# Thirty row products moved into the last round of TensorE's loop, the last group's rows spread by VectorE, and filler products rearranged in the layers

## The chip, the cores and the metric

The kernel runs on all 8 cores of one Trainium2 chip. The metric is the device time of the slowest core, in microseconds. Each core works on its own rows of the picture; no data passes between the cores during the run.

## The reference

The input `x` is (1, 16, 2048, 2048) in float32. Four layers follow each other, each `x = x + conv(group_norm(x))`, where the group norm has 8 groups of 2 channels, and `conv` is a sum of 15 linear maps of a 2048 x 2048 picture that commute with permutations:

```python
for i, blocks in enumerate(PARTITIONS):          # 15 set partitions of (in0, in1, out0, out1)
    Yi = _basis_apply(X, weights[i], blocks, eye_n, ones_n)   # identity, transpose, row/column/diagonal
    Y = Yi if Y is None else Y + Yi                           # sums, spread back, times a 16x16 matrix
return Y + jnp.sum(bias)
x = x + _L0_conv_ref(_gn(x), L0_conv_weights, L0_conv_bias)   # and L1, L2, L3
```

Each map takes the picture, its transpose, its row sums, column sums, diagonal, trace or total, so all four layers together are one map of the input: a 16 x 16 mix of `x` and of its transpose, plus a term for each row, each column and the diagonal. What the norms need are second moments of the input and of its row and column sums.

## The kernel before, in words

**The loop.** Each core reads the whole picture once in 256 tiles of 1032 KB (`early<-band`), 8 tiles to a round ("octet"), 32 rounds. TensorE has a hardware loop over the rounds (line 1061). For each tile it waits for the landing (line 1012), tells the others (`landed`, line 1014), and multiplies 32 chunks of the tile (line 1020) into four PSUM banks that hold the sums of one round. VectorE reduces the same tile (line 837), GpSimd adds those sums into `col_sum` (line 668). At the end of a round ScalarE copies the four banks to `stage` (line 743), and GpSimd copies one column of it, the row sums, to `row_sum` (line 581) and adds the rest to `gram_all` (line 597). In the first two rounds TensorE also transposes a part of the tiles that is kept on the chip for the end.

**The row features.** `spread` is `row_sum` times a constant pattern. Its columns fall into 32 groups (16 blocks `b` by two halves); `by_rows(b, half)` is one float32 product for a group, which the trace shows as two matmul records. ScalarE builds `spread` for rounds 0 to 29 in round 31 (line 767, `spread_early`), GpSimd builds it for rounds 30 and 31 after the loop (line 588, `spread_late`). TensorE does 30 groups behind the loop, a product for the diagonal's mean (line 1095), and then the last 2 groups, behind which stands `from_pe` 1. VectorE then has the features at lines 879 to 887.

**The layers.** From the features come an 80 x 80 covariance (line 1115) and then four short steps, one for each layer, in which TensorE, VectorE and ScalarE hand small tiles to each other (lines 915 to 941 on VectorE, 1128 to 1163 on TensorE). Between them TensorE runs filler products whose result is never read, `spin(count)`, bf16 with 384 columns (line 1078). After the last layer come the coefficients, the column and row terms (lines 1167 to 1191), and then the strips.

**The strips.** 32 steps write the result: TensorE mixes a strip (line 1218, 8 matmul records a step), VectorE adds the terms (line 972), ScalarE's queue issues the stores. Eleven of the 16 units (2 MB each) are read again from memory, five come from what was kept.

Every engine has its own instruction stream, written in the order of the code; semaphores tie them together. Each DMA queue runs in the order of its issues.

Of the kernel before, what the change touches and what calls it, by code (L numbers as in the profile page):

```python
# [30 lines left out]
BLK = 128  # L31
PAIR = 2 * CH
SUB = 4
RANGE = 64
WROWS = 2
WIDE = PAIR * WROWS
# [12 lines left out]
KEPT_UNITS = 5  # L49
DIA_OCTET = 1  # L50
PLACE_FROM = 8
BY_STRIP = 4
BY_HALF = 2
EDGE_STEP = 12
# [242 lines left out]
def build(nc, n, ins, outs, where):  # L297
# [47 lines left out]
    with ctx:  # L345
# [3 lines left out]
        def sem(name):  # L349
            return ctx.enter_context(nc.semaphore(name))  # L350
# [100 lines left out]
        def staged_by(q):  # L451

            return BANKS * (q + 1)
# [45 lines left out]
        landed, bank_done, bank_free = sem("landed"), sem("bank_done"), sem("bank_free")  # L499
        far_masked, far_summed, far_added = sem("far_masked"), sem("far_summed"), sem("far_added")  # L500
        gram_staged, gram_added, rows_added = sem("gram_staged"), sem("gram_added"), sem("rows_added")
        spread_early, spread_late = sem("spread_early"), sem("spread_late")
        rs_done, ones_done = sem("rs_done"), sem("ones_done")
        matrices_in, biases_in = sem("matrices_in"), sem("biases_in")
        mean_cleared, warm_cleared = sem("mean_cleared"), sem("warm_cleared")
# [60 lines left out]
        def _(pool):  # L566
# [7 lines left out]
            def add_octet(q):  # L574

                got = stage[:, q % 2].rearrange("p (m e) w -> p m e w", e=2)
                total = gram_all.rearrange("p (m e) w -> p m e w", e=2)
                pool.wait_ge(gram_staged, staged_by(q))
                rows = row_sum[:, q * REGIONS:(q + 1) * REGIONS].rearrange("p (m e) -> p m e", e=2)
                for e in range(2):  # L580
                    last = nc.gpsimd.tensor_copy(rows[:, :, e], got[:, :, e, 0 if e else WIDE])
                last.then_inc(rows_added, 1)
                if q == octets - 1:

                    pool.wait_ge(rows_added, octets)
                    pool.wait_ge(matrices_in, 1)
                    for h in range(WROWS):
                        last = nc.gpsimd.tensor_tensor(
                            spread[:, h, late], row_sum[:, late].unsqueeze(2).to_broadcast([BLK, late_octets * REGIONS, COLS]),
                            c("v_sub")[:, COLS * h:COLS * h + COLS].unsqueeze(1).to_broadcast([BLK, late_octets * REGIONS, COLS]),  # L590
                            ALU.mult)
                    last.then_inc(spread_late, 1)
                    return
                if q:
                    pool.wait_ge(gram_added, q)
                for e in range(2):
                    last = nc.gpsimd.tensor_tensor(total[:, :, e], total[:, :, e], got[:, :, e, e:e + WIDE], ALU.add)  # L597
                last.then_inc(gram_added, 1)
# [222 lines left out]
        def _(dve):  # L821
# [51 lines left out]
                    link(nc.vector.memset(m80[:, :, :], 0.0))  # L873
                    link(nc.vector.memset(mean_row[:, :], 0.0))

            dve.wait_ge(matrices_in, 1)
            dve.wait_ge(dia_mean, 1)
            own_dia = f1[:, :, 2 * CH:3 * CH]
            tt(own_dia, own_dia, ps[:, 1, 0:CH].unsqueeze(1).to_broadcast([BLK, nb, CH]), ALU.subtract)
# [126 lines left out]
        def _(pe):  # L1006
# [47 lines left out]
            pe.wait_ge(const_in, 16)  # L1054


            pe.nop().then_inc(turn_free, 1)
            pe.nop().then_inc(bank_free, BANKS)
            with pe.register("octet") as octet:
                pe.reg_mov(octet, 0)  # L1060
                with pe.Fori(0, octets):
                    for i in range(OCTET):
                        take(i)
                        with pe.If_lt(octet, turn_octets):
                            pe.wait_ge(turn_free, 1)
                            pe.nop().then_inc(turn_free, -1)
                            turn(i, range(turned_banks[1]))
                            with pe.If_lt(octet, 1):
                                turn(i, range(turned_banks[1], turned_banks[0]))
                        tile_by_banks(i)  # L1070
                    pe.reg_add(octet, octet, 1)

            moving = const[:, 0:192].bitcast(mybir.dt.bfloat16)

            def spin(count, bank=7):

                for _ in range(count):
                    mm(ps[:, bank, BLK:512], moving[:, 0:BLK], moving, start=True, stop=True)  # L1078

            def by_rows(b, half):  # L1080
                first = b // 2 * 2 * per_block + half * per_block
                return mm(ps[64 * half:64 * half + 64, 0, b * PAIR:(b + 1) * PAIR],  # L1082
                          spread[:, b % 2, first:first + per_block].rearrange("p g l -> p (g l)"), c("pair"),
                          start=True, stop=True)

            one = ident[0:1, 0:1]
            pe.wait_ge(strip_kept, kept_tiles)
            pe.wait_ge(spread_early, 1)
            last_rows = [(b, half) for half in range(2) for b in range(nb)
                         if (b // 2 * 2 + half) * per_block == late.start]  # L1090
            for b in range(nb):
                for half in range(2):
                    if (b, half) not in last_rows:
                        by_rows(b, half)
            mm(ps[:, 1, 0:CH], c("mean"), feat_sum[:, 2 * CH:], start=True, stop=True).then_inc(dia_mean, 1)
            pe.wait_ge(spread_late, 1)
            for b, half in last_rows:
                last = by_rows(b, half)
            last.then_inc(from_pe, 1)
# [28 lines left out]
            for layer in range(LAYERS):  # L1128
                ready = 4 * layer + 4
                pe.wait_ge(to_pe, ready - 1 if layer else ready)  # L1130
                mm(ps[0:ROWS, 1, 0:FEATS], state_t[:, :], phi[:, :], start=True, stop=True).then_inc(phi_out, 1)  # L1131
                if layer:
                    pe.wait_ge(to_pe, ready)
                else:
                    pe.wait_ge(mean_copied, 1)
                mm(ps[0:ROWS, 0, 0:1], c("centre"), state[:, FEATS:], start=True, stop=True).then_inc(from_pe, 1)
                if layer == 0:
                    pe.wait_ge(gram_staged, staged_by(octets - 1))
                if layer == LAYERS - 1:
                    pe.wait_ge(f2_done, term_banks)  # L1140
                    for k in range(layer):
                        mm(ps[0:1, 6, 0:ROWS], normed[:, FEATS + k:FEATS + k + 1], step_mean[:, k], start=k == 0, stop=False)
                spin(4, 7)
                pe.wait_ge(to_pe, ready + 1)
                mm(ps[0:ROWS, 2, 0:1], c("energy"), col[:, 2:3], start=True, stop=False)  # L1145
                mm(ps[0:ROWS, 2, 0:1], c("energy_mean"), col[:, 1:2], start=False, stop=True).then_inc(from_pe, 1)
                if layer:
                    spin(7, 7)
                else:
                    for b in range(term_banks * BANK // BLK):  # L1150
                        last = nc.tensor.transpose(ps[0:FEATS, 4 + b * BLK // BANK, b * BLK % BANK:b * BLK % BANK + BLK],
                                                   f1[:, b], ident)
                    last.then_inc(f2_ready, 1)
                pe.wait_ge(to_pe, ready + 2)
                mean_col = normed[:, FEATS + layer:FEATS + layer + 1]
                mm(ps[0:FEATS, 0, 256:256 + ROWS], normed[0:ROWS, 0:FEATS], step_m[0:ROWS, layer],  # L1156
                   start=True, stop=True).then_inc(from_pe, 1)
                if layer < LAYERS - 1:
                    mm(ps[0:ROWS, 3, 0:FEATS], step_m[0:ROWS, layer], normed[0:ROWS, 0:FEATS], start=True, stop=True)
                    mm(ps[0:ROWS, 3, FEATS:FEATS + 1], step_mean[:, layer], mean_col, start=True,  # L1160
                       stop=True).then_inc(from_pe, 1)
                else:
                    mm(ps[0:1, 6, 0:ROWS], mean_col, step_mean[:, layer], start=False, stop=True).then_inc(from_pe, 1)
            pe_in = 4 * LAYERS + 3
            spin(4, 7)
            pe.wait_ge(to_pe, pe_in)
            mm(ps[0:1, 2, 0:CH], m_col[:, :], state_t[:, P_], start=True, stop=True)
            mm(ps[:, 0, 0:CH], c("spread_p"), state_t[:, P_], start=True, stop=False)
            mm(ps[:, 0, 0:CH], c("spread_q"), state_t[:, Q_], start=False, stop=True)
            mm(ps[:, 0, CH:PAIR], c("spread_p"), state_t[:, P_], start=True, stop=False)  # L1170
            mm(ps[:, 0, CH:PAIR], c("spread_nq"), state_t[:, Q_], start=False, stop=True).then_inc(from_pe, 1)
            spin(3)
            by_sub = f2.rearrange("f (g a) -> f g a", a=SUB)

            def col_terms(b):
# [93 lines left out]
```

## Time and profile before

| what | value |
|---|---|
| times of three runs | 1010.3, 1012.98 (median), 1014.43 us |
| the profiled execution's own time | 1011.82 us |
| its span, slowest core (core 5) | 1010.0 us |
| spans of the 8 cores | 1001.8 to 1010.0 us |
| TensorE, VectorE, GpSimd, ScalarE busy | 75%, 75%, 50%, 8% of the span |
| mean DMA rate | 326 GB/s |

The span runs from the first to the last instruction of the slowest core; 1.8 us of the profiled time lie around it. A matmul's end is modelled, so neighbouring matmul records overlap by some 0.15 us. A float32 product is two load and two matmul records.

### The profile page before, as it was taken

The page shows a single profiled execution, that of the slowest core. Times are in us where ns is not written, and L with a number is a line of the kernel's source. Part 1 is how long each engine was busy: PE and PEld are TensorE (multiplying, and loading weights), DVE is VectorE, ACT ScalarE, POOL GpSimd, SP SyncE. Part 2 cuts the span into 40 slices and gives each one's busy share as a digit, 9 for nine tenths or more (in the row PEclk, how much of TensorE's full clock was granted, in tenths as well). Part 3 has the DMA queues.
Part 4 walks back from the last instruction along what each step waited for, and adds up shares of the span by engine and source line. Part 5 has one row for each costly group of instructions (what it writes and reads, how often), then busy time and mean ns, then how long its engine had stood idle before and what let it go on. Part 6 is the DMA issues. An engine that isn't in the chain of part 4 may idle for free. (4 is left out here: it accounts for less than half of the span.)

```text
span 1010.0 us, 38339 instructions; the slowest of 8 cores (1001.8 to 1010.0 us)
## 1 busy us (share of the span) xinstructions
PE 754.8 (75%) x17198; PEld 640.0 (63%) x17198; DVE 753.1 (75%) x451; ACT 85.6 (8%) x216; POOL 500.0 (50%) x917
## 2 busy tenths in 40 slices
PE   9997667667777777777767676777676778999990
PEld 6897666667666666666667666666666666544440
DVE  2698877777888888787877787878787885476760
ACT  3420000000000000000000000000000012100000
POOL 2188877854655465545654665465546562000000
PEclk9999999999999999999999999999999999999995
DMA  9999999999999999999999999999999999499998
GB/s 275 326 329 335 329 332 331 330 331 332 332 335 335 332 329 331 329 334 334 334 330 333 330 333 334 331 333 334 332 333 327 333 337 337 160 308 309 365 353 324
DMA packets 42755, 329.43 MB, mean 326 GB/s; under 512 B 4866, under 2 KB 5250, under 8 KB 6114
## 3 DMA queue, kind: packets, MB, share of 16 engines
q1 hardware_dynamic: 39024, 295.00, 85.7%
q10 hardware_dynamic: 3698, 34.07, 9.8%
q14 instruction: 23, 0.19, 0.1%
q8 instruction: 10, 0.16, 0.1%
HBM read 295.35 MB, written 33.70 MB: 326 GB/s over the span
## 5 line engine op out<-in xcount | busy, mean ns | idle before, releaser
L1020 PE MATMUL ps<-early 128*64 128x65 f32 x16384 | 579.4, 228 | 223.2 <-PEq L1013 177.5
L837 DVE TENSOR_REDUCE ring_own<-early 128x64 f32<-128x2048 f32 x256 | 582.2, 2286 | 174.5 <-PEq L1014 170.2
L1020 PEld LDWEIGHTS ps<-early 128*64 128x64 f32 x16384 | 544.5, 142 | 258.6 <-issue 258.4
L668 POOL TENSOR_TENSOR col_sum<-col_sum,ring_own 64x64 f32<-64x64 f32 (+7 forms) x544 | 167.4, 308 | 281.8 <-DVE ring_own L837 250.9
L610 POOL TENSOR_TENSOR ring_own<-early,const 32x1024 f32<-32x1024 f32 x64 | 185.4, 2914 | 24.7 <-PEq L1014 10.9
L743 ACT ACTIVATE stage<-ps 128x260 f32<-128x260 f32 x128 | 49.7, 388 | 715.7 <-PE ps L1020 704.5
L846 DVE TENSOR_REDUCE far_sum<-ring_own 32x64 f32<-32x2048 f32 x32 | 72.9, 2277 | 3.3 <-POOL ring_own L610 2.6
L597 POOL TENSOR_TENSOR shared<-shared,stage 128x512 f32<-128x512 f32 x62 | 72.6, 1192 | 0.0
L1218 PE MATMUL ps<-ring_own,mixer 128*128 128x512 f32 x96 | 43.3, 612 | 0.4 <-DVE ring_own L972 0.4
L972 DVE SCALAR_TENSOR_TENSOR ring_own<-ps,row_sum,stage 128x1024 f32<-128x1024 f32 x24 | 29.7, 1280 | 14.4 <-PE ps L1218 14.4
L1218 PE MATMUL ps<-early,mixer 128*128 128x512 f32 x80 | 35.0, 594 | 0.0
L1218 PE MATMUL ps<-ring_own,kept_mixer 128*128 128x512 f32 x80 | 34.5, 592 | 0.0
L1218 PEld LDWEIGHTS ps<-ring_own,mixer 128*128 128x128 f32 x96 | 18.7, 196 | 24.2 <-issue 23.6
L972 DVE SCALAR_TENSOR_TENSOR ring_own<-ps,row_sum,ring_own 128x1024 f32<-128x1024 f32 x20 | 24.8, 1279 | 10.8 <-PE ps L1218 10.8
L972 DVE SCALAR_TENSOR_TENSOR early<-ps,row_sum,stage 128x1024 f32<-128x1024 f32 x20 | 24.9, 1281 | 10.4 <-PE ps L1218 10.4
L1218 PEld LDWEIGHTS ps<-ring_own,kept_mixer 128*128 128x128 f32 x80 | 15.2, 190 | 19.1 <-issue 18.9
L1218 PEld LDWEIGHTS ps<-early,mixer 128*128 128x128 f32 x80 | 15.0, 190 | 18.3 <-issue 18.3
L716 ACT ACTIVATE ring_own<-ps 128x512 f32<-128x512 f32 (+1 forms) x40 | 20.6, 581 | 41.8 <-PE ps L1045 41.8
L1045 PE MATMUL ps<-const,early 128*128 128x128 f32 x160 | 21.1, 278 | 2.4 <-issue 1.5
L1045 PEld LDWEIGHTS ps<-const,early 128*128 128x128 f32 x160 | 17.2, 141 | 4.2 <-issue 3.3
L644 POOL TENSOR_SCALAR ring_own<-ring_own,const 96x64 f32<-96x64 f32 x33 | 14.5, 440 | 3.2
L1053 PE MATMUL ps<-ring_own 128*128 128x384 bf16 x54 | 11.5, 386 | 1.1 <-DVE ring_own L830 1.1
(173 smaller groups left out, 176.2 us busy)
## 6 DMA issues: line engine op xcount, KB each, us to landing
early<-band SPq DMA_DIRECT2D x256, 1032.0 KB, 22.0
strips_out<-ring_own ACTq DMA_DIRECT2D x7, 2048.0 KB, 27.8
ring_own<-strips_in SPq DMA_DIRECT2D x6, 2048.0 KB, 17.3
early<-strips_in SPq DMA_DIRECT2D x5, 2048.0 KB, 26.8
strips_out<-ring_own ACTq DMA_DIRECT2D x8, 1024.0 KB, 17.4
strips_out<-early ACTq DMA_DIRECT2D x4, 2048.0 KB, 29.1
strips_out<-early ACTq DMA_DIRECT2D x4, 512.0 KB, 2.8
const<-const_f SPq DMA_DIRECT2D x1, 838.5 KB, 7.9
```

The lines of the kernel that those rows point to most:

```text
L597: last = nc.gpsimd.tensor_tensor(total[:, :, e], total[:, :, e], got[:, :, e, e:e + WIDE], ALU.add)
L610: last = nc.gpsimd.tensor_tensor(to[:, odd], got[:, :, :, odd], mask[:, :, odd].unsqueeze(1).to_broadcast([HALF, WIDE, EIGHTS, COLS]), ALU ...
L644: link(nc.gpsimd.tensor_scalar(part_w, wt[:, k], by[:, i:i + 1], None, ALU.mult))
L668: last = nc.gpsimd.tensor_tensor(to, to, part_sum[lo:hi, t % sums, h:end], ALU.add)
L716: last = nc.scalar.activation(kept(g, 4, lo + i * BLK, BLK - lo), got[:, :, lo:], ACT.Copy)
L743: nc.scalar.activation(by_bank[:, b], regions[:, b], ACT.Copy).then_inc(gram_staged, 1)
L837: nc.vector.tensor_reduce(part_sum[:, t % sums].rearrange("p h c -> p c h"), rows_of(s, e), AX.XYZ, ALU.add).then_inc(summed, 1)
L846: nc.vector.tensor_reduce(far_sum[lo:lo + HALF].rearrange("p h c -> p c h"), far_rows[lo:lo + HALF].rearrange("p (o w i) -> p w o i", o=2, ...
L972: return nc.vector.scalar_tensor_tensor(strip_buf(p // 2, p % 2)[:, k * n // 2:(k + 1) * n // 2].rearrange("p (b w) -> p b w", w=BANK), ps ...
L1020: last = mm(regions[lane:lane + WIDE, m // BANK_REGIONS, m % BANK_REGIONS], chunk(i // 2, i % 2, k, False), chunk(i // 2, i % 2, k, True), ...
L1045: last = nc.tensor.transpose(turned_groups(b)[:, k], four_rows(i // 2, i % 2, 4 * b + k), ident)
L1218: last = mm(ps[:, first + b, 0:BANK], kept_mixer[:, :] if u in kept_units else mix, buf[:, b * BANK:(b + 1) * BANK], start=True, stop=True)
```

## The change

The 30 groups' products, which stood behind the loop, stand in the loop's body behind tile 3 of a round, under a condition that holds in the last round only. GpSimd spreads round 30's rows in round 31 (it still copies that round's sums to `row_sum`), and no longer copies or spreads those of round 31: VectorE makes that part of `spread` straight from `stage` by four small products, behind the loop and ahead of the diagonal's. In the layers 2 and 4 shorter fillers of 128 columns are added at two places, three layers each; ahead of the last coefficients 2 of 4 fillers go, and the 3 behind them.

```diff
+ROWS_AFTER = 3
...
                 pool.wait_ge(gram_staged, staged_by(q))
+                if q == octets - 1:
+                    return
                 rows = row_sum[:, q * REGIONS:(q + 1) * REGIONS].rearrange("p (m e) -> p m e", e=2)
...
-                if q == octets - 1:
-
-                    pool.wait_ge(rows_added, octets)
+                if q == late_range:
+
+                    pool.wait_ge(rows_added, q + 1)
                     pool.wait_ge(matrices_in, 1)
+                    own_rows = slice(q * REGIONS, (q + 1) * REGIONS)
                     for h in range(WROWS):
                         last = nc.gpsimd.tensor_tensor(
-                            spread[:, h, late], row_sum[:, late].unsqueeze(2).to_broadcast([BLK, late_octets * REGIONS, COLS]),
+                            spread[:, h, own_rows], row_sum[:, own_rows].unsqueeze(2).to_broadcast([BLK, REGIONS, COLS]),
...
                     last.then_inc(spread_late, 1)
-                    return
...
-            dve.wait_ge(matrices_in, 1)
+            dve.wait_ge(gram_staged, staged_by(octets - 1))
+            got = stage[:, (octets - 1) % 2].rearrange("p (m e) w -> p m e w", e=2)
+            to = spread[:, :, (octets - 1) * REGIONS:, :].rearrange("p h (m e) l -> p h m e l", e=2)
+            for h in range(WROWS):
+                for e in range(2):
+                    last = tt(to[:, h, :, e], got[:, :, e, 0 if e else WIDE].unsqueeze(2).to_broadcast([BLK, REGIONS // 2, COLS]),
+                              c("v_sub")[:, COLS * h:COLS * h + COLS].unsqueeze(1).to_broadcast([BLK, REGIONS // 2, COLS]),
+                              ALU.mult)
+            last.then_inc(spread_last, 1)
             dve.wait_ge(dia_mean, 1)
...
                         tile_by_banks(i)
+                        if i == ROWS_AFTER:
+                            with pe.If_eq(octet, octets - 1):
+                                pe.wait_ge(strip_kept, kept_tiles)
+                                pe.wait_ge(spread_early, 1)
+                                for b in range(nb):
+                                    for half in range(2):
+                                        if (b, half) not in last_rows:
+                                            by_rows(b, half)
...
+            def short_spin(count):
+
+                for _ in range(count):
+                    mm(ps[:, 7, 384:512], moving[:, 0:BLK], moving[:, 0:BLK], start=True, stop=True)
...
             pe.wait_ge(strip_kept, kept_tiles)
-            pe.wait_ge(spread_early, 1)
...
-            for b in range(nb):
-                for half in range(2):
-                    if (b, half) not in last_rows:
-                        by_rows(b, half)
             mm(ps[:, 1, 0:CH], c("mean"), feat_sum[:, 2 * CH:], start=True, stop=True).then_inc(dia_mean, 1)
             pe.wait_ge(spread_late, 1)
+            pe.wait_ge(spread_last, 1)
             for b, half in last_rows:
...
                 if layer:
                     spin(7, 7)
+                    short_spin(4)
...
                     mm(ps[0:ROWS, 3, FEATS:FEATS + 1], step_mean[:, layer], mean_col, start=True,
                        stop=True).then_inc(from_pe, 1)
+                    short_spin(2)
...
-            spin(4, 7)
+            spin(2, 7)
             pe.wait_ge(to_pe, pe_in)
...
-            spin(3)
```

TensorE's stream in the changed kernel, the middle of the loop's body: L1031 are a tile's chunks, L1056 the transposes of the first rounds, L1070 the row products.

```order
L1031 MATMUL ps<-early 64x65 x32
L1091 COMPARE_AND_BRANCH
L1070 MATMUL ps<-const,ring_own 64x32 x30
L1091 UNCONDITIONAL_BRANCH
L1083 COMPARE_AND_BRANCH
```

And its stream before, from the last tile of the body to the features (L1061 is the loop's branch back):

```order
L1061 COMPARE_AND_BRANCH
L1082 MATMUL ps<-const,ring_own 64x32 x30
L1095 MATMUL ps<-feat_sum,const 128x16
L1082 MATMUL ps<-const,ring_own 64x32 x2
L1105 MATMUL ps<-dia_in 16x16 x16
L1107 MATMUL ps<-ring_own 32x32 x8
```

The 30 products stood behind the loop's last branch; now they stand in its body, in front of tile 4's wait, and in all other rounds they are jumped over.

VectorE's stream in the changed kernel, from the last tile's reduction (L840) to the features; the row L884 is new:

```order
L840 TENSOR_REDUCE ring_own<-early 128x32x2 x4
L884 TENSOR_TENSOR ring_own<-stage,const 128x8x2 x4
L890 TENSOR_TENSOR shared<-shared,ps 128x16x16
L894 SCALAR_TENSOR_TENSOR shared<-col_sum,ps 128x16x16
L896 SCALAR_TENSOR_TENSOR shared<-col_sum,ps 128x16x16
```

The four new products stand ahead of the diagonal's subtraction, which was VectorE's first operation behind the loop.

GpSimd's stream before, from the last addition of column sums (L668) to the end; L581 and L588 are the copies and the spreading:

```order
L668 TENSOR_TENSOR col_sum<-col_sum,ring_own 32x64
L581 COPY row_sum<-stage 128x8 x2
L588 TENSOR_TENSOR ring_own<-row_sum,const 128x64 x2
L691 TENSOR_TENSOR shared<-stage 128x512
L694 TENSOR_TENSOR shared<-shared 128x256
```

The same place in the changed kernel:

```order
L671 TENSOR_TENSOR col_sum<-col_sum,ring_own 32x64
L694 TENSOR_TENSOR shared<-stage 128x512
L697 TENSOR_TENSOR shared<-shared 128x256
```

Copies and spreading are gone from behind the loop; a spreading of half the size stands earlier, in round 31.

## Rows read from the trace of the kernel before

**Rows 1.** The cores: span and mean granted TensorE clock.

```profile
core 5: 1010.0 us, clock 0.980
```

**Rows 2.** Stretches: engines' busy time, then TensorE's clock, DMA share, GB/s.

```profile
800.00:837.00 37.00, 26.36 (x768) 24.83 (x765) 30.00 (x14) 5.49 (x12) 22.72 (x43) 1.00 0.98 336
864.00:870.00 6.00, 6.00 (x40) 3.46 (x39) 1.50 (x9) 1.73 (x4) 0.00 (x0) 1.00 0.13 55
900.00:911.00 11.00, 11.00 (x27) 4.84 (x26) 7.43 (x6) 0.00 (x0) 0.00 (x0) 1.00 1.00 305
985.00:1010.00 25.00, 0.00 (x0) 0.00 (x0) 1.93 (x2) 0.00 (x0) 0.00 (x0) 0.59 0.89 324
```

**Rows 3.** Waits, whole span: us in total, times, longest.

```profile
PE ps L1020 <- PEq L1013: 177.5, 170, 2.2
```

**Rows 4.** Timeline of TensorE, tiles 3 to 7 of the last round.

```profile
821.18 2.23 PE L1020 MATMUL ps<-early 128*64 128x65 f32 x64 [0.74 <-PEq L1013]
824.24 2.25 PE L1020 MATMUL ps<-early 128*64 128x65 f32 x64 [0.83 <-PEq L1013]
827.64 2.25 PE L1020 MATMUL ps<-early 128*64 128x65 f32 x64 [1.15 <-PEq L1013]
831.21 2.25 PE L1020 MATMUL ps<-early 128*64 128x65 f32 x64 [1.32 <-PEq L1013]
834.53 2.23 PE L1020 MATMUL ps<-early 128*64 128x65 f32 x64 [1.08 <-PEq L1013]
```

**Rows 5.** The chain that ended last, behind the loop: start, us, what.

```profile
836.76 1.83 PE ps L1082 x60
838.59 0.34 PE ps L1095 x2
839.02 0.30 DVE shared L879
839.38 0.42 DVE shared L883
```

**Rows 6.** Timeline of ScalarE, GpSimd, TensorE and VectorE, the operations at the change.

```profile
836.81 0.39 ACT L743 ACTIVATE stage<-ps 128x260 f32<-128x260 f32 x1
836.64 0.71 POOL L668 TENSOR_TENSOR col_sum<-col_sum,ring_own 96x64 f32<-96x64 f32 x2 [2.62 <-DVE ring_own L837]
838.85 0.42 PE L1082 MATMUL ps<-const,ring_own 128*64 128x32 f32 x4
843.97 0.17 DVE L908 TENSOR_TENSOR rs<-gram_own 128x16 f32<-128x16 f32 x1
844.07 0.17 DVE L909 TENSOR_TENSOR rs<-gram_own 128x16 f32<-128x16 f32 x1
```

**Rows 7.** Timeline of TensorE in the second layer, where the short fillers go.

```profile
855.04 0.27 PE L1160 MATMUL ps<-normed,step_mean 97*96 97x1 f32 x2
855.39 0.40 PE L1131 MATMUL ps<-phi,state_t 80*96 80x80 f32 x2
856.91 1.30 PE L1078 MATMUL ps<-const 128*128 128x384 bf16 x7
858.51 0.39 PE L1156 MATMUL ps<-step_m,normed 96*80 96x96 f32 x2 [0.30 <-DVE normed L933]
```

**Rows 8.** The chain at the fillers that are removed.

```profile
863.54 0.76 PE ps L1078 x4
865.42 0.50 PE ps L1078 x3
```

**Rows 9.** VectorE's timeline beside them.

```profile
863.32 0.25 DVE L935 TENSOR_TENSOR state_t<-state_t,ps 80x96 f32<-80x96 f32 x1 [0.48 <-PE ps L1156]
864.40 0.22 DVE L949 COPY coef_t<-coef 80x128 f32<-80x128 f32 x1
```

**Rows 10.** TensorE's instruction fetches: whole span, 0 to 60 us, 837 to 1010 us.

```profile
q8 instruction: 10, 0.16, 0.1%
q8 instruction: 5, 0.08, 0.5%
q8 instruction: 5, 0.08, 0.2%
```

**Rows 11.** Timeline of TensorE in the first round, a stop without a releaser.

```profile
37.31 1.52 PE L1045 MATMUL ps<-const,early 128*128 128x128 f32 x12 [1.53 <-issue]
```

More of the change, by code:

```diff
@@ L501, in build @@
         gram_staged, gram_added, rows_added = sem("gram_staged"), sem("gram_added"), sem("rows_added")
-        spread_early, spread_late = sem("spread_early"), sem("spread_late")
+        spread_early, spread_late, spread_last = sem("spread_early"), sem("spread_late"), sem("spread_last")
         rs_done, ones_done = sem("rs_done"), sem("ones_done")
@@ L582, in add_octet @@
                 last.then_inc(rows_added, 1)
-                if q == octets - 1:
-                    pool.wait_ge(rows_added, octets)
+                if q == late_range:
+                    pool.wait_ge(rows_added, q + 1)
                     pool.wait_ge(matrices_in, 1)
+                    own_rows = slice(q * REGIONS, (q + 1) * REGIONS)
                     for h in range(WROWS):
                         last = nc.gpsimd.tensor_tensor(
-                            spread[:, h, late], row_sum[:, late].unsqueeze(2).to_broadcast([BLK, late_octets * REGIONS, COLS]),
-                            c("v_sub")[:, COLS * h:COLS * h + COLS].unsqueeze(1).to_broadcast([BLK, late_octets * REGIONS, COLS]),
+                            spread[:, h, own_rows], row_sum[:, own_rows].unsqueeze(2).to_broadcast([BLK, REGIONS, COLS]),
+                            c("v_sub")[:, COLS * h:COLS * h + COLS].unsqueeze(1).to_broadcast([BLK, REGIONS, COLS]),
                             ALU.mult)
                     last.then_inc(spread_late, 1)
-                    return
                 if q:
@@ L1054, in _, with by_rows @@
             pe.wait_ge(const_in, 16)
+            def by_rows(b, half):
+                first = b // 2 * 2 * per_block + half * per_block
+                return mm(ps[64 * half:64 * half + 64, 0, b * PAIR:(b + 1) * PAIR],
+                          spread[:, b % 2, first:first + per_block].rearrange("p g l -> p (g l)"), c("pair"),
+                          start=True, stop=True)
+            last_rows = [(b, half) for half in range(2) for b in range(nb)
+                         if (b // 2 * 2 + half) * per_block == late.start]
             pe.nop().then_inc(turn_free, 1)
@@ L1078, in spin @@
                     mm(ps[:, bank, BLK:512], moving[:, 0:BLK], moving, start=True, stop=True)
[L1080 to L1084, printed above, removed]
             one = ident[0:1, 0:1]
             pe.wait_ge(strip_kept, kept_tiles)
-            pe.wait_ge(spread_early, 1)
-            last_rows = [(b, half) for half in range(2) for b in range(nb)
-                         if (b // 2 * 2 + half) * per_block == late.start]
-            for b in range(nb):
-                for half in range(2):
-                    if (b, half) not in last_rows:
-                        by_rows(b, half)
             mm(ps[:, 1, 0:CH], c("mean"), feat_sum[:, 2 * CH:], start=True, stop=True).then_inc(dia_mean, 1)
             pe.wait_ge(spread_late, 1)
+            pe.wait_ge(spread_last, 1)
             for b, half in last_rows:
```

## The prediction

> **What bounds the kernel now.** I read the cores first: core 5 is the slowest, with a granted clock of 0.98 [rows 1]. Then the stretches. In the loop (800 to 837 us) TensorE is busy for 26.4 of 37 us and VectorE for 30.0, while the DMA share is 0.98 at 336 GB/s [rows 2]: the loop runs at the pace of its loads. The waits say the same, 177.5 us in 170 waits of the chunks for a tile to land [rows 3]. Between 837 and 870 us the picture turns: by 864 to 870 us the DMA engines carry 55 GB/s [rows 2], since all buffers are full and no result exists yet. This stretch is a serial chain of small steps, and each microsecond on it moves the first store. From 900 us the DMA share is 1.00 again, with TensorE busy for all of 11 us [rows 2]: strips are computed as fast as TensorE can and stored as fast as DMA can. The last 25 us hold no matmul and 324 GB/s of stores [rows 2], a backlog. Either way the end hangs on when the first strip starts: matmuls and stores both shift with it. So a microsecond taken from the chain between 836.76 and the first strip is worth one at the end, and a microsecond of TensorE in the loop is worth nothing while it fits between two landings.
>
> **The change, part by part.**
>
> *The 30 products leave the chain.* They take 1.83 us of it, from 836.76 to 838.59, with the mean's product (0.34) and VectorE's line 879 behind them; line 883, the first that needs all groups, starts at 839.38 [rows 5]. What is late next? The last two groups, since they need round 31's sums. Behind the loop's end ScalarE's last copy runs from 836.81 to 837.20 [rows 6]. VectorE's four products follow. No row shows this operation (128 x 16 elements out of `stage`, with a broadcast pattern); the nearest are lines 908 and 909, 128 x 16, 0.17 us each and 0.10 apart [rows 6], so four take 3 x 0.10 + 0.17 = 0.47 us, from 837.24 to 837.71. Nothing else queues in front of them: the last reduction ends before, and the new wait holds up only line 879, which is needed no earlier than line 883. TensorE's last two groups take 0.42 us [rows 6], from 837.75 to 838.17. Line 879 (0.30 on the chain [rows 5]) runs beside them on VectorE, to about 838.0. `col_sum` is complete at 837.35 [rows 6], so it isn't late either. Line 883 starts at about 838.21 instead of 839.38: **1.17 us** gained. The four products could be dearer, up to 0.39 us each as ScalarE's copy of 128 x 260 (sum 1.56 us, gain 0.1), or cheaper, 0.10 each with no tail (gain 1.24). I take the first value, as the shape of lines 908 and 909 is nearly the same.
>
> *The 30 products enter the loop.* They start when tile 3 of the last round ends, at 823.4, and take some 2.0 us, to about 825.5. Tile 4 had started at 824.24 and now starts 1.2 us late; ahead of tiles 5, 6 and 7 TensorE was idle for 1.15, 1.32 and 1.08 us [rows 4], 3.55 in all, so it is back on time with tile 5 or 6, and the loop ends at 836.76 as before. Cost 0. The cover is 3.5 us of late start at tile 4 in place of 1.2; beyond it each microsecond is lost. The announcement of tile 4 stands behind the products too, so VectorE's reduction of it comes up to 1.2 us later; VectorE is 30.0 of 37 us busy here, 7 us of cover. `spread_early` was built just after round 30, a dozen microseconds earlier. The loads in flight don't depend on it, and the strips' loads, whose slots come free up to 1.2 us later, end before DMA runs empty anyway.
>
> *The branch.* Each of the 32 rounds has one more compare and branch. TensorE stands idle about 1 us ahead of each tile for its landing [rows 3, 4], so the sum takes nothing for it. The Trainium skill's page "Advanced Engine Details and Errata", section "Control Flow Timing", gives about 108 ns for a compare-and-branch; by that and with no cover it would be an estimated 3.5 us, and the sum would turn from a gain into a loss. No row here shows a branch by itself, but each tile already has one and none is visible on the chain.
>
> *GpSimd.* A smaller spreading (0.3 to 0.6 us) enters round 31, where it is 22.7 of 37 us busy [rows 2]; two copies and a spreading leave the tail. Its last product, `gram_total`, comes earlier and wasn't waited for. 0.
>
> *Fillers removed.* The 4 ahead of the coefficients hold the chain for 0.76 us [rows 8], though `state_t`, what they bridge, is there at 863.57 [rows 9], as good as when they start. Two fewer: 0.38 us gained. The 3 behind hold it for 0.50 us [rows 8]; what comes after needs `coef_t`, ready at 864.62 [rows 9], before even the earlier end. All 0.50 are gained: together **0.88 us**, with 0.7 as the lower end, if some 0.2 of wait shows up in their place.
>
> *Short fillers added.* The nearest row is 1.30 us for 7 fillers of 384 columns, the last of them ending 0.30 us before the next product [rows 7]. The spacing of one is about 0.16 to 0.19 us, and a short one has a third of the columns: between 0.055 and 0.16 us. Four in the pause take 0.22 to 0.64, and the pause is 0.30 plus the 0.15 by which modelled ends reach too far. Two go between line 1160 and line 1131, which start 0.35 us apart with two records between [rows 7]: 0.11 to 0.32 against some 0.2. At the low price they are hidden, at the high one they cost 0.2 + 0.1 us in each of three layers, 0.9. As bf16 products run at their column count elsewhere here, I take **0.1 us** in all.
>
> **The sum.** 1.17 + 0.88 - 0.1 = 1.95 us. The profiled execution took 1011.82 us (span 1010.0 and 1.8 around it) and would take 1009.9. The median shown is 1012.98, 1.2 above it, so the forecast on that basis is 1012.98 - 1.95 = **1011.0 us**. Half a per cent, 5 us, is about what a measurement of this kernel can tell from no change; the forecast is a gain that lies inside it. With both ends of the unknowns the change gives 0.1 + 0.7 - 0.9 = -0.1 to 1.24 + 0.88 = 2.1 us.
>
> **Rivals.**
>
> *The chain gets no shorter.* The wait for the 30 products turns into one for VectorE's products and for TensorE to restart behind them, and short fillers eat what is left: the low end above, 1013.1 us. For it speaks that the new link ScalarE, VectorE, TensorE, VectorE has three handovers; against it, that handovers take 0.04 us in the chain. 12%.
>
> *The granted clock falls in the layers (the slower side).* The 30 products kept TensorE busy from 836.76 to 838.59; now it works for about 0.8 us of the first 1.4 behind the loop, and 5 long fillers go. If the clock goes from 2.4 to 1.2 GHz in a layer, TensorE's share of it counts twice. That share is 2.1 us of the 3.9 between two starts of line 1131, added up from the chain, so one layer costs at most 2.1 us and eats the gain; with four, 8.4 - 1.95 puts the time at 1019.4. It decides when more than one layer is hit, and it is a loss beyond 0.5% with more than three. Against it: in the loop TensorE pauses for 0.7 to 1.3 us ahead of each tile and stands at 1.00 [rows 2, 4], as it does to 870 us. 6%.
>
> *The loop's code no longer stays on the engine.* TensorE's queue fetched 10 blocks of 16 KB in the whole span, 5 before 60 us and 5 from 837 us on, none in the 31 rounds between [rows 10]. So the body, 1,590 instructions, is held. It grows by some 125, 8%. Behind the loop 5 blocks served about 1,250 instructions, 250 a block, so the body goes from 6.4 blocks to 6.9. Should a round need one block more than is held, each round would fetch 7: 31 x 7 x 16 KB = 3.5 MB, at 336 GB/s 10.4 us more, 1021.4 in all, and far more if the stops of the first round (1.53 us [rows 11]) outgrew the 1.0 us a tile that is free. The Trainium skill, "Runtime: NRT & Kernel Launch", section "Instruction fetch mechanics", says both that only two cache lines exist, so that a taken branch out of them forces a fetch, and that TensorE has 128 KiB. By the first, the loop before would fetch in every round; the trace disagrees with it, 0 fetches from 60 to 837 us. By the second the larger body still fits. 4%.
>
> *Something outside this account* makes it faster by over 0.5%: 4%.
>
> **The numbers.** Forecast 74%, 1010.5 to 1012.0 on the median's basis; its scatter is that of three runs, 1010.3 to 1014.4, some 2 us either way. The range 1007.0 to 1015.0 holds the forecast, the first rival and their scatter; it leaves out the clock's fall in two or more layers, the code, and the outside case. Faster by over 0.5%: 0.05. Slower: 0.09, from the clock and the code. Within 0.5%: 0.86.
>
> **What the profile after would show.** The row products (64 records, 60 of them between tiles 3 and 4 of the last round) with tile 5 or 6 back on its landing; the loop's end where it was; four VectorE products of 0.1 to 0.2 us; the subtraction of line 883 about 1.45 us behind the loop's end, before 2.6; the chain from there to the first strip 0.8 us shorter (before, 839.38 to 869.57); a clock of 1.00 from 837 to 870 us; 10 or 11 fetches of code, none in the middle rounds. I would be wrong by VectorE's products at 0.3 us and more each, by a late tile 7, or by short fillers on the chain.

## The result, and the profile after

The change makes the kernel slower: the ratio of its times to those of before is 1.0042, 95% interval 1.0027 to 1.0056. The medians are 1016.92 us (20 runs) and 1013.1 us (20 runs). I had forecast 1011.0, a gain of 1.95 us, within 1007 to 1015. The profiled execution took 1019.19 us with a span of 1017.3 us, so it lies above its median as the one of before lay below its own; what follows compares stretches, not the two spans. Some executions of any kernel have a die that runs at a lower granted clock: ratios leave out the slowest of these, and the core means further down leave out all in which any core's granted clock is under 0.93.

I use three measures throughout. The *loop's end* is the end of the last tile's chunks. The *tail* is the time from there to the second group of strip products (the chain's piece of 92 matmuls). The *early rate* is the DMA rate from 50 to 110 us. Each is the mean over the eight cores of the profiled execution.

| | loop's end | tail | early rate |
|---|---|---|---|
| before | 833.9 us | 35.03 us | 327.1 GB/s |
| after | 838.2 us | 37.2 us | 315.0 GB/s |

**Behind the loop.** The chain of the slowest core after, core 2, beside [rows 5]: start, us, what.

```profile
840.50 2.26 PE ps L1031 x61
842.76 0.02 issue
842.78 0.40 ACT stage L746
843.18 0.02 issue
843.21 1.35 DVE ring_own L884 x4
844.55 0.14 issue
844.69 0.40 PE ps L1070 x4
845.09 0.03 issue
845.14 0.05 issue
845.19 0.42 DVE shared L894
```

The 60 records of row products are gone from the chain, as forecast, and the link ScalarE, VectorE, TensorE is there. But VectorE's four products take 1.35 us where I had 0.47, and line 894 starts 2.43 us behind the loop's end, against 2.62 before. Their single durations (minimum, median, maximum) show why:

```profile
L884 DVE TENSOR_TENSOR ring_own<-stage,const x4: 170/174/1073, 843.2 to 843.5; 128x16 f32<-128x16 f32 x4
```

Three last 0.17 us, as lines 908 and 909 do [rows 6]; one lasts 1.07. At the same time GpSimd makes its first addition, which now isn't held up by copies, and the two end within 0.1 us of each other:

```profile
843.40 1.11 POOL L694 TENSOR_TENSOR shared<-stage 128x512 f32<-128x512 f32 x1
```

**The clock.** Stretches of core 2 after; the first of the last three columns is TensorE's granted clock.

```profile
842.00:847.00 5.00, 3.27 (x78) 2.95 (x74) 3.90 (x9) 1.02 (x4) 3.55 (x7) 0.84 1.00 324
847.00:850.00 3.00, 2.89 (x17) 1.83 (x18) 2.12 (x9) 1.42 (x2) 0.51 (x1) 0.70 0.99 328
850.00:872.00 22.00, 21.63 (x190) 15.70 (x190) 10.06 (x62) 2.87 (x8) 0.00 (x0) 1.00 0.71 247
872.00:880.00 8.00, 8.00 (x29) 3.74 (x29) 0.46 (x2) 3.75 (x5) 0.00 (x0) 0.57 0.02 10
880.00:885.00 5.00, 5.00 (x13) 2.14 (x13) 4.05 (x4) 0.00 (x0) 0.00 (x0) 1.00 0.45 184
```

The clock falls to 1.2 GHz twice: once around 845 to 848 us, right behind the loop (the *early fall*), and once from 872 to 880 us, at the column terms and the first strip (the *late fall*). The late fall in the chain:

```profile
870.92 0.22 PE ps L1193 x2
871.14 0.81 PE ps L1197 x2
872.35 1.38 PE ps L1197 x2
874.18 1.73 PE ps L1197 x2
876.42 3.46 PE ps L1239 x4
880.10 39.53 PE ps L1239 x92
```

The third column term takes 1.73 us (before, every one 0.72 to 0.92), the first four strip products 3.46 us where each core took 1.91 before. After, 7 of 8 cores have an early fall and 5 of 8 a late one; before, 1 and 0.

**In the loop.** The loop's end is no longer where it was. In the last round all went as forecast (core 5): the products stand in 2 us between tiles 3 and 4, and tile 5 waits for its landing again.

```profile
828.14 2.25 PE L1031 MATMUL ps<-early 128*64 128x65 f32 x64 [0.84 <-PEq L1024]
830.21 1.94 PE L1070 MATMUL ps<-const,ring_own 128*64 128x32 f32 x59
832.04 2.23 PE L1031 MATMUL ps<-early 128*64 128x65 f32 x63
834.87 2.23 PE L1031 MATMUL ps<-early 128*64 128x65 f32 x64 [0.59 <-PEq L1024]
```

The first round is what differs. TensorE's timeline, core 5 of the kernel after, then its code fetches from 0 to 60 us, for [rows 11] and [rows 10]:

```profile
35.27 3.16 PE L1031 MATMUL ps<-early 128*64 128x65 f32 x55 [2.91 <-issue]
...
q8 instruction: 6, 0.10, 0.9%
```

A stop of 2.91 us inside tile 4's chunks, and a sixth fetch. The stretch from 50 to 110 us, core 3, before and after:

```profile
50.00:110.00 60.00, 53.06 (x1450) 50.00 (x1448) 51.01 (x24) 12.53 (x38) 49.47 (x93) 1.00 0.97 322
```

```profile
50.00:110.00 60.00, 55.39 (x1444) 52.44 (x1440) 52.44 (x28) 13.04 (x39) 47.25 (x90) 0.94 0.91 305
```

The DMA share falls from 0.97 to 0.91: the load queue ran short, in a loop whose pace is its loads. Not every core shows it (core 5 has 331 and 333 GB/s); the mean over the eight is 327.1 and 315.0.

### The profile page after: what moved, and what is told of

It is laid out like the page before. It is cut to its first block and busy times, and to the rows that moved or that the text cites. A ratio compares the mean times of both kernels' runs of the same rounds, so it can differ in the third digit from the quotient of the medians.

```text
span 1017.3 us, 38399 instructions; the slowest of 8 cores (1007.9 to 1017.3 us)
## 1 busy us (share of the span) xinstructions
PE 760.3 (75%) x17211; PEld 646.3 (64%) x17211; DVE 754.3 (74%) x455; ACT 85.6 (8%) x216; POOL 499.7 (49%) x915
## 5 line engine op out<-in xcount | busy, mean ns | idle before, releaser
L1031 PE MATMUL ps<-early 128*64 128x65 f32 x16384 | 582.8, 229 | 225.7 <-PEq L1024 187.4
L840 DVE TENSOR_REDUCE ring_own<-early 128x64 f32<-128x2048 f32 x256 | 582.1, 2286 | 179.2 <-PEq L1025 170.9
L1031 PEld LDWEIGHTS ps<-early 128*64 128x64 f32 x16384 | 549.1, 143 | 259.6 <-issue 259.4
L746 ACT ACTIVATE stage<-ps 128x260 f32<-128x260 f32 x128 | 49.7, 388 | 719.0 <-PE ps L1031 708.4
L1239 PE MATMUL ps<-ring_own,kept_mixer 128*128 128x512 f32 x80 | 34.5, 592 | 0.0
L1056 PE MATMUL ps<-const,early 128*128 128x128 f32 x160 | 20.8, 277 | 1.4 <-PEq L1085 1.3
L1056 PEld LDWEIGHTS ps<-const,early 128*128 128x128 f32 x160 | 17.2, 141 | 3.1 <-issue 2.1
```

Source lines behind the costliest of these rows:

```text
L746: nc.scalar.activation(by_bank[:, b], regions[:, b], ACT.Copy).then_inc(gram_staged, 1)
L840: nc.vector.tensor_reduce(part_sum[:, t % sums].rearrange("p h c -> p c h"), rows_of(s, e), AX.XYZ, ALU.add).then_inc(summed, 1)
L1031: last = mm(regions[lane:lane + WIDE, m // BANK_REGIONS, m % BANK_REGIONS], chunk(i // 2, i % 2, k, False), chunk(i // 2, i % 2, k, True), ...
L1056: last = nc.tensor.transpose(turned_groups(b)[:, k], four_rows(i // 2, i % 2, 4 * b + k), ident)
L1239: last = mm(ps[:, first + b, 0:BANK], kept_mixer[:, :] if u in kept_units else mix, buf[:, b * BANK:(b + 1) * BANK], start=True, stop=True)
```

## The experiments

Three theories. *Code*: the block in the loop's body, jumped over in 31 rounds, makes TensorE late in the first round, and the load queue runs short. *Clock*: fewer products behind the loop and fewer fillers let the clock fall. *Port*: VectorE's long product waits for GpSimd. The rival to the first is that the loop ends later by chance, and all of the loss lies in the tail.

Each run has the kernel before beside it on the same chip (12 or 10 runs against 35 or 36). Chips differ by 7 us, so only ratios and differences are compared. "Core mean" is the mean span of all eight cores over the runs, less that of before on the same chip, with its standard error. Tail, early rate and falls are of one profiled execution each.

| run | ratio (95%) | core mean, us | tail | early rate | early / late falls |
|---|---|---|---|---|---|
| e1 dead code | 1.0022 (1.0001, 1.0043) | +1.0 ± 0.4 | 35.14 | 317.8 | 2 / 0 |
| e2 loop only | 1.0037 (1.001, 1.0064) | +1.0 ± 0.5 | 35.2 | 320.9 | 5 / 0 |
| e3 fillers only | 1.0017 (0.9992, 1.0042) | +1.1 ± 0.3 | 36.30 | 324.8 | 0 / 5 |
| e4 after, old fillers | 1.0027 (1.0009, 1.0045) | +2.2 ± 0.6 | 35.3 | 309.1 | 7 / 0 |
| e5 after, GpSimd held | 1.004 (1.0018, 1.0062) | +1.5 ± 0.4 | 35.0 | 315.1 | 4 / 4 |
| e6 held, bridged, old fillers | 1.0023 (1.0001, 1.0045) | +0.6 ± 0.4 | 34.09 | 317.1 | 0 / 0 |
| e7 before, without spin(3) | 1.0002 (0.9991, 1.0012) | -0.3 ± 0.2 | 35.75 | 328.2 | 1 / 3 |
| e8 before, spin(2) | 1.0013 (1.0, 1.0027) | +0.1 ± 0.2 | 34.73 | 326.2 | 1 / 0 |
| e9 mended, merged products | 1.0024 (1.0002, 1.0046) | +1.2 ± 0.5 | 33.77 | 315.2 | 0 / 0 |
| e10 before, merged, spin(2) | 1.0027 (1.0001, 1.0053) | +2.1 ± 0.3 | 36.9 | 327.2 | 7 / 0 |
| e11 dead merged code | 1.0004 (0.9977, 1.0032) | +1.9 ± 0.3 | 34.93 | 316.4 | 0 / 0 |
| e12 dead code at the end | 1.0017 (0.9995, 1.004) | +0.9 ± 0.4 | 35.02 | 319.9 | 1 / 0 |

### e1: the code alone

```diff
                         tile_by_banks(i)
+                        if i == ROWS_AFTER:
+                            with pe.If_eq(octet, octets):      # never
+                                ... the waits and the 30 products
```

> Nothing of the change but its code in the loop: the block of 30 products stands behind tile 3 of the loop's body under a condition that never holds, and the products run behind the loop as before. Theory 'code' (the jumped-over block makes TensorE wait for instructions in the first round, its lateness empties the load queue, and the loop ends later): a stop of 2.5 us or more without a releaser near tile 4 of the first round, 6 instruction fetches before 60 us instead of 5, the mean loop end over eight cores 2 to 5 us later than 833.9, the time 2 to 4 us longer than before. Theory 'clock' (all of the loss is behind the loop): time within 0.5 us of before, loop end as before. Both: the way from the loop's end to the second group of strip products stays at 35.0 us.

Slower by 0.22%, just clear of no change, with a tail as before. The loop's end is at 836.3 us instead of 833.9, in 6 of 8 cores later; that alone proves little, as it is at 835.6 in e3, whose loop is unchanged. The first round is the better sign. TensorE in it, core 5, before and then with the dead code:

```profile
35.13 0.66 PE L1045 MATMUL ps<-const,early 128*128 128x128 f32 x4
...
38.76 2.24 PE L1020 MATMUL ps<-early 128*64 128x65 f32 x64
...
47.40 2.25 PE L1020 MATMUL ps<-early 128*64 128x65 f32 x64
```

```profile
34.18 0.53 PE L1021 MATMUL ps<-early 128*64 128x65 f32 x9
37.35 1.99 PE L1021 MATMUL ps<-early 128*64 128x65 f32 x55 [2.64 <-issue]
...
44.97 0.53 PE L1021 MATMUL ps<-early 128*64 128x65 f32 x10 [1.82 <-issue]
...
53.05 2.23 PE L1021 MATMUL ps<-early 128*64 128x65 f32 x64
```

Both first stops end at the same moment, 37.31 [rows 11] and 37.35 us: the next block of code, which TensorE's queue fetched at 34.9 us in both, has come. The first kernel had by then done all of tile 4 and four transposes of tile 5; the second has 55 of tile 4's 64 records still to do, as some of the block that it had loaded was code to be jumped over. With tile 5 it is 2.4 us behind. It then stops a second time, for 1.82 us, and loses more to a granted clock of 0.51 from 46 to 49 us:

```profile
46.00:49.00 3.00, 3.00 (x20) 2.67 (x20) 2.96 (x7) 2.04 (x4) 0.32 (x1) 0.51 1.03 355
```

Its last tile of the first round ends at 55.3 us instead of 49.7; over the eight cores the mean is 53.7 instead of 51.4. Theory *code* holds.

### e2: the loop's part alone

```diff
+                        if i == ROWS_AFTER:
+                            with pe.If_eq(octet, octets - 1):
+                                ... the 30 products
-            for b in range(nb): ...                            # behind the loop
```

> The 30 products in the last round of the loop, with GpSimd's spreading and all fillers as before. Theory 'code': loop end 2 to 5 us later, as in the run with dead code; behind the loop the last groups wait for GpSimd's spreading (ready 838.4 - 836.8 = 1.6 us behind the loop's end), so line 883 comes about 2.1 us behind it instead of 2.62. Theory 'clock': loop end as before, and the clock falls behind the loop in most cores if it is the missing products that drop it; if it is the missing fillers, the clock stays at 2.4 GHz and the tail is 34.5 us.

Line 883's counterpart comes 2.2 us behind the loop's end, as expected. Where the clock holds (3 cores) the tail is 34.5 us, as expected. But 5 cores have the early fall, with all the old fillers in place: it comes with the stretch that the missing products leave, in which TensorE stands idle for 1.3 us. The loop's end (834.4) doesn't show the loss by itself, against my expectation of 2 to 5 us; the early rate (320.9) and the times do.

### e3: the fillers alone

```diff
+                    short_spin(4)
...
+                    short_spin(2)
...
-            spin(4, 7)
+            spin(2, 7)
...
-            spin(3)
```

> The kernel before with the edits of the fillers alone: 2 and 4 short ones added, 2 and 3 long ones removed. If the missing fillers drop the clock: TensorE at 1.2 GHz for a stretch between the last layer and the first strips on most cores, the tail 36 us or more instead of 35.0, time 1 to 2 us longer. If the missing 30 products (TensorE idle behind the loop) drop it: clock 1.00 throughout, tail 34.1 to 34.2 us (0.88 shorter), time 1012 or the same as before. Theory 'code' expects no later loop end here.

Both at once: on 3 cores the clock holds and the tail is 34.2 us, 0.73 us shorter, close to the gain that I had worked out; on 5 it falls late and the tail is 37.3 to 38.1. The column terms and first strip products of core 1 (held) and core 0 (fell):

```profile
864.86 0.92 PE ps L1182 x2
866.17 0.92 PE ps L1182 x2
867.39 1.91 PE ps L1224 x4
```

```profile
864.53 1.42 PE ps L1182 x2
866.41 1.73 PE ps L1182 x2
868.64 3.42 PE ps L1224 x4
```

### e4: the change with the old fillers

The fillers' edits of e3, reversed, on the changed kernel.

> The changed kernel with the fillers of before. If the fillers drop the clock near the strips: no clock fall between 864 and 885 us, tail 34.8 us (VectorE's four products still cost 1.3 us). If the idle time behind the loop drops it: a fall at the covariance remains. Theory 'code': loop end as late as in the changed kernel (838 us), so the time stays 2 to 4 us above before.

No late fall in any core, but the early one in 7; the tail is half a microsecond above what I expected for it. e4 and e3 add up: 0.27% and 0.17% against 0.42% for the whole change, each with an interval of about 0.2% either way.

### e5 and e6: the port, and a bridge

```diff
+            pool.wait_ge(spread_last, 1)                       # e5, e6: ahead of line 694
...
+            spin(6, 2)                                         # e6: behind the diagonal's mean
             pe.wait_ge(spread_late, 1)
             pe.wait_ge(spread_last, 1)
```

e6 also has the fillers of before.

> The changed kernel, with GpSimd's summing tree held back until VectorE has made its four products. Theory 'port' (one of the four, 1.07 us, waits for GpSimd's addition of 128 x 512 that runs at the same time): all four at 0.17 us, the sum over them 0.47 us instead of 1.35, and line 883's counterpart starts 1.55 us behind the loop's end instead of 2.43. Theory 'operand' (the long one is slow by its access pattern): 1.07 us stays. In both the tail stays long (36 us or more) by the clock, and the loop's end late, since fillers and code are those of the changed kernel.

> The changed kernel with the fillers of before, GpSimd's tree held back, and 6 long fillers of 384 columns between the loop and the last two groups. If it is TensorE's idle stretch behind the loop that drops the clock at the covariance: no or one core of eight with a fall (changed kernel 7, with old fillers 7), tail 33.9 to 34.2 us. If the fall has another cause, as many cores fall as before. The loop's end stays late by its code, so the time is 0 to 1 us above before: 1012.5 to 1013.8 on this basis.

VectorE's four products in e5, core 5:

```profile
L885 DVE TENSOR_TENSOR ring_own<-stage,const x4: 169/170/176, 843.9 to 844.2; 128x16 f32<-128x16 f32 x4
```

All four at 0.17 us, and line 894's counterpart 1.55 us behind the loop's end: theory *port*, to the last tenth. The Trainium skill, "SBUF — State Buffer", section "Who interferes with whom", says that a VectorE instruction with two SBUF inputs contends with a GpSimd instruction that reads SBUF, and calls the pair of ports that they share an exclusive lock. The trace agrees: one product of 1.07 us instead of 0.17 beside an addition of 1.11.

In e6 the clock stays at 1.00 behind the loop on all eight cores, and the tail is 34.08 to 34.10 us on each. I expected this; six fillers in the idle stretch behind the loop cure the early fall, which the shorter wait alone (e5) leaves on 4 cores. The time is still 0.23% above before, with the code still in the loop.

### e7 and e8: which fillers hold the clock

```diff
-            spin(3)                                            # e7
...
-            spin(4, 7)                                         # e8
+            spin(2, 7)
```

> The kernel before without the 3 fillers ahead of the column terms and nothing else. If these are what held the clock: a fall on about five of eight cores at the terms or the first strips, tail mean 36 us, time 1 us longer. If they are not needed: clock 1.00, tail 34.4 to 34.5 us (0.5 shorter), time as before.

> The kernel before with 2 instead of 4 fillers behind the last layer and nothing else. Tail 34.55 to 34.6 us (0.35 to 0.38 shorter) with the clock at 1.00 on at least seven cores if only the three behind matter; a fall on several cores if these two matter too.

Without the three, 3 of 8 cores fall late; the other five have 34.5 us. With two instead of four, none does, and the tail is 34.6 us on seven cores. So the traces say that the three behind the coefficients hold the clock, and that two of the four ahead of them can go, which shortens the tail by 0.33 us. The times show neither: e8 is no faster, and e7 isn't the 1 us slower that I expected (core mean -0.3 ± 0.2). The loss of e3, +1.1, comes back in neither of its two halves; it stands on 5 late falls against 3, and e3 alone also has the short fillers; why it falls more often there is open.

### e9 and e10: a better version?

```diff
+            def both_rows(b):
+                first = b // 2 * 2 * per_block
+                return mm(ps[:, 0, b * PAIR:(b + 1) * PAIR],
+                          spread[:, b % 2, first:first + 2 * per_block]..., c("pair"), start=True, stop=True)
```

e9 is e6 with 14 such products and 2 of the old kind in the loop, and spin(2); e10 is the kernel before with both, behind the loop.

> The changed kernel mended at its three places: GpSimd's tree held back, 6 fillers behind the loop, the fillers of before but for 2 instead of 4 behind the last layer; and the two halves of a block are one product of 128 columns, 14 + 2 instead of 30 products, which halves the code in the loop. Tail 33.7 to 33.8 us on all cores (34.09 less 0.32), no fall of the clock. If the loss in the loop goes with the amount of code: half of 1.2 to 1.6 us is left, and the time is 0.3 to 0.8 us below before (ratio 0.9995 or less). If it goes with the jump itself or with a sixth fetch: 1.2 to 1.6 us stay, and the time is that of before.

> The kernel before with 2 instead of 4 fillers behind the last layer, and the products behind the loop merged to 14 + 2 of 128 columns. If products are bound by issue (30 ns a record, whatever their columns): they take 0.95 instead of 1.83 us, GpSimd's spreading becomes the last to arrive (1.6 us behind the loop's end), line 883 comes 2.1 us behind the loop's end, tail 34.1 us if the clock holds. If they are bound by the weights' load of 128 columns (some 60 ns a record): 1.8 us as before, tail 34.6. Loop as before, 5 fetches, so the time is 0.3 to 0.8 us below before.

e9 has the shortest tail of all, 33.77 us, 1.26 less than before, and is no faster: 0.24% slower. The chain of e10 behind the loop (core 4) shows that my price for a merged product missed at both ends:

```profile
841.51 3.24 PE ps L1088 x28
844.75 0.35 PE ps L1082 x4
```

0.116 us a record instead of 0.030: 28 records of 128 columns take 1.8 times as long as 60 of 64 [rows 5]. And the clock falls early in 7 cores although TensorE has no gap behind the loop. No version tried beats the kernel before.

### e11 and e12: how much code, and where

e11 is e1 with the merged block, half as long. e12 is e1 with `ROWS_AFTER = 7`.

> As the run with dead code, but with the 14 + 2 merged products in the block that is never entered: 64 matmul and load instructions instead of 120. If the loss goes with the amount of code jumped over: the stop at tile 4 of the first round about half as much longer (around 2.3 us, between some 1.6 before and 2.9 with the full block), mean of all core spans 0.6 us above before. If it goes with the jump itself: 1.2 us above, as with the full block.

> As the run with dead code, but the block stands behind tile 7, at the end of the body, instead of behind tile 3. If TensorE is short of instructions for all of the first round (the code comes at the pace of its fetches), the place doesn't matter: the end of the first round is as late, and the mean of all core spans about 1.2 us above before. If it is the stop in the middle of the round that hurts: stops as in the kernel before (1 to 2.6 us at tile 5), the mean 0 to 0.5 us above.

Half the code costs as much: the stop at tile 4 is 2.9 us in the mean of the cores, as in e1, where half would have given 2.3; the early rate is 316.4 and the core mean +1.9, though the ratio, 1.0004, is too wide to tell. So the loss doesn't go with the amount. Nor does it go with a sixth fetch in the first round: 7 of 8 cores of e11 have 5 before 60 us, and the sixth comes at about 79 us (core 0, from 60 to 837 us):

```profile
q8 instruction: 1, 0.02, 0.0%
```

At the end of the body (e12) there are six fetches before 60 us on all cores, and yet the stop in the middle is that of before (core 5: 1.53 us). The early rate is 319.9 and the core mean +0.9, above the 0 to 0.5 that I expected from a stop in the middle alone: some loss is left. It is half of e11's on the same chip but no less than e1's on another, so how much the place saves stays open.

Over all profiles, the five kernels without the block have early rates of 324.8 to 328.2, the nine with it 309.1 to 320.9; their means, 326.7 and 316.3, differ by 3.2%, which over 60 us is 1.9 us of loads. TensorE's first round ends at 50.0 to 51.7 us (mean of the eight cores) in the five without the block, and at 52.9 to 55.1 in the eight that have it behind tile 3. The times agree: core mean less the change of the tail, which is what the loop lost, is 0.8 to 2.5 us in e1, e2, e4, e5, e6, e9, e11 and e12, 1.5 in the mean, and -1.1 to 0.4, -0.2 in the mean, in e3, e7, e8 and e10.

A rival that I hadn't listed is the compare and branch that the block adds to each of the 32 rounds. The landings of the tiles speak against it: the loss is there when the loop's 33rd tile lands (mean of the cores 119.3 to 120.3 us without the block, 120.5 to 121.8 with it), and from that landing to the last one it doesn't grow (712.6 us in e1, 712.9 in e3, whose loop is unchanged, on the same chip).

## Why the prediction was wrong

- **"The 30 products enter the loop: cost 0".** The step that failed first. In the last round it held exactly, and the branch, also 0, shows no cost of its own. But neither these two terms nor the rival on the loop's code priced code that is jumped over. What I had not weighed is the first round. I had its rows: a stop of 1.53 us without a releaser [rows 11] and five fetches of code in it [rows 10]. I used them only to ask whether the body still fits, and priced the stops as something that would come in every round. It fits, as the fetches show (none from 60 us to the loop's end). But in the first round TensorE runs at the pace at which its code arrives, a block every 7 to 8 us (core 5 before: fetched at 19.4, 27.3, 34.9, 42.0 and 49.3 us), and code that is only jumped over takes its share of each. Measured with e1: 1.0 ± 0.4 us of core mean, 0.22% of the time, and about 1.5 us over all the versions that have the block. The cover that I named, TensorE's idle time ahead of each tile, isn't there in that round.
- **"The four products: 0.47 us".** Mis-sized: 1.35 us, by the wait for GpSimd. I had noted that GpSimd's tail becomes shorter and called it 0; it was the cause. The gain behind the loop was 0.19 us instead of 1.17 on the slowest core. Held back (e5) the sum was right, 1.55 us for my 1.45.
- **"Fillers removed: 0.88 us".** The tail was 0.73 us shorter where the clock held, and 2.4 to 3.2 us longer on the cores where it fell (e3), 1.3 us longer in the mean. I had asked only whether they bridged a wait for data; they also held the clock.
- **"Short fillers: 0.1 us".** Right, at most that: e3's 0.83 us at the column terms are e7's 0.49 and e8's 0.33 together.
- **"The granted clock falls", 6%.** This rival came true beside the code, and at 6% I held it far too unlikely: it fell behind the loop, where the products are missing, and at the column terms and first strips, where the long fillers are, and not in the layers, where I had priced it at 2.1 us each. I argued that TensorE pauses as long ahead of each tile in the loop at a clock of 1.00, and the comparison was poor: it falls in the loop too, now and then (core 5's 0.98 [rows 1] is made of 0.99 from 60 to 837 us and 0.93 behind it).

In sum, on one chip: the code +1.0 us, the products' absence and VectorE's wait +1.2 ± 0.7 (e4 less e1, of which the tails show 0.2), the fillers +1.1 (e3), 3.3 us of core mean; on the slowest core's time, 0.42%. The code's share is shown by e1 and by every version with the block. How the rest divides is known only within these errors.

## What to carry to other kernels

The first round of this hardware loop ran like straight-line code that is still arriving: look for stops without a releaser there before adding anything to the body, even a block that is jumped over, and most of all where the loop's loads can't wait. Take a filler away only with the granted clock of all cores before your eyes, as one core of eight, the slowest, may be one that held. When work is taken off one engine, ask which of its next operations now starts earlier, and whom it meets there.

## What the runs showed that I had not expected

- Code arrives on TensorE in blocks of 16 KB through its own queue, each asked for shortly before it is needed; beside the tiles' loads (DMA share 0.95 from 0 to 60 us, core 5 before) a stop in the first round lasts 0.2 to 4.8 us. In e9 and e11 one more block comes at about 79 us, and no stop of over 0.3 us without a releaser goes with it. The Trainium skill, "Runtime: NRT & Kernel Launch", section "Instruction fetch mechanics", says that the sequencer streams code by itself and the cost of a boundary is mostly hidden. The trace agrees with it behind the loop, where no fetch shows on the chain, and disagrees in the first round.
- Two float32 products of 64 stationary columns that lie in different halves of the array's columns take 0.03 us a record, one of 128 columns with the same work 0.116. The Trainium skill's page "TensorEngine Tiling (Array Packing)", section "When to Use Tiling", names 64 columns as the size at which two products share the array. The trace agrees in direction; the difference here is a factor of 3.8 a record, 1.8 for the whole.
- A clock that falls a few microseconds behind the idle stretch: that stretch of 1.6 us lies right behind the loop, and the half-speed products up to 10 us behind it. In e10 it fell after a stretch without any idle time. Why there is open.
